# Expert slots in tiles of 128, two tiles of any experts in a pass, and an unrolled last stage

**Profiler page.** How to read it: one execution, slowest core, us unless ns; L and a number is a source line. 1 busy time by engine, 2 the same in 40 slices (tenths; PEclk the granted TensorE clock), 3 DMA queues, 4 the chain that set the end, 5 groups by cost and what they waited for, 6 DMA issues and landing times. The chain is left out here.

```text
span 1570.0 us, 23042 instructions
## 1 busy us (share of the span) xinstructions
PE 1095.8 (70%) x6992; PEld 807.8 (51%) x6992; DVE 1177.0 (75%) x2160; ACT 492.6 (31%) x991; POOL 611.9 (39%) x512
## 2 busy tenths in 40 slices
PE   4516554455307978987578988898978898556665
PEld 3415554344203867876146656665656565344444
DVE  6588997944683788887788786777776877477777
ACT  2426665110045432322013232333232333122221
POOL 0010000009700247775661706070706070877775
PEclk9857888567658998999799999999999999888887
DMA  9015555998233004444235554555554555266664
GB/s 345 21 57 216 213 193 173 289 330 306 83 107 121 1 15 151 170 167 149 90 104 165 163 165 141 164 175 167 151 164 141 164 172 173 91 191 196 200 194 143
DMA packets 254749, 251.98 MB, mean 160 GB/s; under 512 B 19520, under 2 KB 239040, under 8 KB 252608
## 3 DMA queue, kind: packets, MB, share of 16 engines
q1 hardware_dynamic: 207008, 182.87, 37.1%
q10 hardware_dynamic: 35360, 34.35, 7.2%
q0 software_dynamic: 12288, 33.57, 6.8%
HBM read 145.60 MB, written 105.12 MB: 160 GB/s over the span
## 5 line engine op out<-in xcount | busy, mean ns | idle before, releaser
L1716 POOL TENSOR_TENSOR j_acc<-j_acc,j_pr 128x1024 f32<-128x1024 f32 x80 | 189.3, 2366 | 20.8 <-DVEq L1788 9.9
L1582 PE MATMUL j_hp<-j_xT,j_wa 128*128 128x256 f32 x768 | 183.8, 383 | 0.0
L1582 PEld LDWEIGHTS j_hp<-j_xT,j_wa 128*128 128x128 f32 x768 | 147.7, 193 | 27.8 <-issue 8.1
L1889 POOL DMA_INDIRECT m_gt<-slots_out,m_ix x128 | 127.5, 996 | 56.3 <-issue 31.0
L1716 POOL TENSOR_TENSOR j_acc<-j_pr 128x1024 f32<-128x1024 f32 x8 | 18.8, 2352 | 329.1 <-DVEq L1788 329.1
L1104 POOL DMA_INDIRECT slots_in<-g_xr,SIDX x108 | 120.8, 1119 | 38.3 <-issue 32.0
L1607 PE MATMUL j_slot<-K,j_sh 128*128 128x512 f32 x224 | 117.0, 641 | 21.4 <-DVE j_prod L1749 12.0
L1757 DVE TENSOR_REDUCE j_sc<-j_prod 128x32 f32<-128x1024 f32 x104 | 127.7, 1228 | 3.6
L1607 PE MATMUL j_slot<-V,j_sh 128*128 128x512 f32 x224 | 114.1, 624 | 21.2 <-DVE j_pr L1780 16.0
L1656 ACT COPY j_ob<-j_op 128x512 f32<-128x512 f32 x96 | 56.3, 586 | 216.5 <-PE j_op L1594 216.4
L590 PE MATMUL c_vtp<-ident,c_v 128*128 128x128 f32 x256 | 44.6, 347 | 105.1 <-DVE c_v L517 105.1
(11 more groups left out here) (305 smaller groups left out, 2469.5 us busy)
## 6 DMA issues: line engine op xcount, KB each, us to landing
slots_in<-zero SPq DMA_DIRECT2D x24, 1024.0 KB, 5.3
j_xs<-slots_in SPq DMA_DIRECT2D x96, 256.0 KB, 3.2
j_wa<-in_L_ffn_W_dram SPq DMA_DIRECT2D x192, 128.0 KB, 2.7
slots_out<-j_ob ACTq DMA_DIRECT2D x96, 256.0 KB, 2.6
v_powers<-c_v SPq DMA_DIRECT2D x16, 1024.0 KB, 4.0
e_table<-padded_taps SPq DMA_DIRECT2D x32, 512.0 KB, 7.3
e_table<-v_powers SPq DMA_DIRECT2D x32, 512.0 KB, 6.1
j_wb<-in_L_ffn_W_dram SPq DMA_DIRECT2D x96, 128.0 KB, 3.0
```

Of the source, the lines that this page charges most:

```text
L1582: last = pe.matmul(hp[b][:, i, :], WA[b][:, i, d, :], xT[b][:, d, :], start=(d == 0), stop=(d == KD - 1))
L1716: pool.tensor_tensor(dst, first[:], PR[n % NPR][:], ALU.add).then_inc(folded, 1)
L1889: pool.indirect_dma_start(gt[b][:, n, :], None, o_dram, bass.IndirectOffsetOnAxis(ix[b][:, n:n + 1], 0)).then_inc(got[b], 16)
```

**Timings so far.**

| what | value |
|---|---|
| profiled execution, its own time | 1571.74 us |
| its span | 1570.0 us |
| busy in the span: TensorE, VectorE, ScalarE, GpSimd | 70%, 75%, 31%, 39% |
| 960 to 1160 us (experts and attention), busy: TensorE, VectorE | 179.43 us, 158.38 us |
| the same stretch: granted TensorE clock, busy share of the DMA engines | 0.97, 0.56 |
| 1361 to 1570 us (last stage), busy: VectorE, TensorE, GpSimd | 149.29, 130.12, 140.53 us |
| the same stretch: granted clock, DMA share | 0.82, 0.62 |

**Task.**

```python
scores = softmax(xf @ Wg)                      # 32 experts
weights, indices = top_k(scores, 4)            # 4 of 32 for each of 4096 tokens: 16384 pairs
C = 4 * 4 * T // 32                            # at most C = 2048 pairs of one expert are kept
for e in range(32):                            # W1, W3: 256x128, W2: 128x256
    out = (silu(xg @ W1[e]) * (xg @ W3[e])) @ W2[e] * w[:, None]
    y = y.at[tok].add(out)
z = swiglu(xf, Ws1, Ws2, Ws3)                  # shared expert
g = silu(y + z)
fq = elu(q) + 1                                # linear attention beside a sparse one
h = tele + conv + (fq @ kv) / (fq . sum(fk) + 1e-6)
out = x + (xn + h @ Wo) * g
```

**Modification.** Slots are handed out in tiles of 128: 128 + 32 = 160 tiles instead of 96 groups of 256, so 20480 slots instead of 24576. A pass takes two tiles that follow each other, each with an expert of its own: it loads two sets of weights, and `hidden` multiplies 128 columns at a time. There are 80 passes. 20 DMAs clear the slots. The list of each tile's expert, which VectorE builds in the routing stage, grows from 96 to 160 entries. The last stage is written out for each tile: the gathers take their indices from `GIDX` in place and not from a copy, the minimum with zero moves from VectorE to ScalarE (a Relu), and the addition of the normalised rows `xr` moves from VectorE to TensorE (a product with the identity).

```diff
-NGR = T * TOPK // GT + NE
-SLOTS = NGR * GT
+NTL = T * TOPK // P + NE
+NGR = NTL // 2
+SLOTS = NTL * P
+CLEARS = SLOTS // 1024
...
-                ts(ng[:], ng[:], 1.0 / GT, (GT - 1.0) / GT - 0.5 + 0.5 / GT, ALU.mult, ALU.add)
+                ts(ng[:], ng[:], 1.0 / P, (P - 1.0) / P - 0.5 + 0.5 / P, ALU.mult, ALU.add)
...
-                tt(G1[:], c[:].unsqueeze(1).to_broadcast([P, NGR, NE]), ig[:].unsqueeze(2).to_broadcast([P, NGR, NE]),
+                tt(G1[:], c[:].unsqueeze(1).to_broadcast([P, NTL, NE]), ig[:].unsqueeze(2).to_broadcast([P, NTL, NE]),
                    ALU.is_le)
                 link(ve.tensor_reduce(ex[:], G1[:], AX_X, ALU.add))
...
-        WA = [k.sb(f"j_wa{b}", [P, 2, KD, HM]) for b in range(2)]
-        WB = [k.sb(f"j_wb{r}", [P, D]) for r in range(RING)]
+        WA = [k.sb(f"j_wa{b}", [P, 2, 2, KD, HM]) for b in range(2)]
+        WB = [k.sb(f"j_wb{r}", [P, 2, D]) for r in range(RING)]
...
-                    e = sp.value_load(EXP[0:1, bass.ds(g, 1)], min_val=0, max_val=NE - 1)
+                    e = [sp.value_load(EXP[0:1, bass.ds(2 * g + t, 1)], min_val=0, max_val=NE - 1) for t in range(2)]
...
-                    for i, w in enumerate((w1, w3)):
-                        sp.dma_start(WA[b][:, i, :, :], w[bass.ds(e, 1)].rearrange("e (k p) n -> p (e k) n", p=P)
-                                     ).then_inc(wa_in[b], 16)
+                    for t in range(2):
+                        for i, w in enumerate((w1, w3)):
+                            sp.dma_start(WA[b][:, t, i, :, :], w[bass.ds(e[t], 1)].rearrange("e (k p) n -> p (e k) n", p=P)
+                                         ).then_inc(wa_in[b], 16)
...
                     for i in range(2):
-                        for d in range(KD):
-                            last = pe.matmul(hp[b][:, i, :], WA[b][:, i, d, :], xT[b][:, d, :],
-                                             start=(d == 0), stop=(d == KD - 1))
+                        for t in range(2):
+                            own = slice(t * P, (t + 1) * P)
+                            for d in range(KD):
+                                last = pe.matmul(hp[b][:, i, own], WA[b][:, t, i, d, :], xT[b][:, d, own],
+                                                 start=(d == 0), stop=(d == KD - 1))
...
-                    pool.tensor_copy(ix[b][:], GIDX[:, bass.ds(j, 1), :].rearrange("p a n -> p (a n)")
-                                     ).then_inc(ix_ready, 1)
-                    pool.wait_ge(ix_ready, j + 1)
-                    pool.sem_inc(waited, 1)
                     for n in range(TOPK):
                         pool.indirect_dma_start(gt[b][:, n, :], None, o_dram,
-                                                bass.IndirectOffsetOnAxis(ix[b][:, n:n + 1], 0)).then_inc(got[b], 16)
-                by_rings(pool, NJ, step)
+                                                bass.IndirectOffsetOnAxis(GIDX[:, j, n:n + 1], 0)).then_inc(got[b], 16)
...
+                    rows_of(pe, j)
+                    pe.matmul(ap[b][:], ident[:], xr[r][:], start=False, stop=False)
...
+                    act.activation(by_head(ex[b]), heads(Q, j), ACT.Relu, scale=-1.0).then_inc(min_ready, 1)
                     act.wait_ge(min_ready, j + 1)
-                    act.activation(ex[b][:], ex[b][:], ACT.Exp).then_inc(ex_ready, 1)
+                    act.activation(ex[b][:], ex[b][:], ACT.Exp, scale=-1.0).then_inc(ex_ready, 1)
...
-                        total = link(ve.tensor_tensor(s1[b][:], ap[b][:], xr[r2][:], ALU.add))
-                    if has(-1):
-                        low(j + 1, c)
```

More of the change, by code:

```diff
@@ L650, in _ @@
                         store_taps(g - 1)
-                    clear_slots(sp, xs_dram, zero, cleared, 9 + g, 10 + g if g < NG - 1 else 9 + NG - 1)
+                    clear_slots(sp, xs_dram, zero, cleared, min(9 + g, CLEARS), min(10 + g, CLEARS))
                 store_taps(NG - 1)
                 sp.wait_ge(padded, 16)
-                sp.wait_ge(cleared, 16 * (NG - 1))
+                sp.wait_ge(cleared, 16 * (CLEARS - 9))
                 for b in two:
@@ L1014, in stage_projections_and_routing @@
         E, A, B, OH, SL, PR = (K[:, n, :, :] for n in range(6))
-        G1 = K[:, 5:8, :, :].rearrange("p h j e -> p (h j) e")
+        G1 = K[:, 3:8, :, :].rearrange("p h j e -> p (h j) e")
         M8, IF = K[:, 6, :, 0:8], K[:, 7, :, 0:8]
@@ L1018, in stage_projections_and_routing @@
         mx, POS, KEPT = k.sb("h_mx", [P, NJ]), k.sb("h_pos", [P, NJ, TOPK]), k.sb("h_kept", [P, NJ, TOPK])
-        ie, ig = k.sb("h_ie", [P, NE]), k.sb("h_ig", [P, NGR])
+        ie, ig = k.sb("h_ie", [P, NE]), k.sb("h_ig", [P, NTL])
         tri, ones = k.sb("h_tri", [P, P]), k.sb("h_ones", [P, P])
-        ng, sa, sb_, ex = k.sb("h_ng", [P, NE]), k.sb("h_sa", [P, NE]), k.sb("h_sb", [P, NE]), low[0][:, 0:NGR]
+        ng, sa, sb_, ex = k.sb("h_ng", [P, NE]), k.sb("h_sa", [P, NE]), k.sb("h_sb", [P, NE]), low[0][:, 0:NTL]
         bank = [k.ps(f"g_bank{n}", [P, 2 * D]) for n in range(8)]
@@ L1084, in _ @@
                                allow_small_or_imprecise_dtypes=True))
-                link(pool.iota(ig[:], pattern=[[1, NGR]], base=0, channel_multiplier=0,
+                link(pool.iota(ig[:], pattern=[[1, NTL]], base=0, channel_multiplier=0,
                                allow_small_or_imprecise_dtypes=True))
@@ L1337, in _ @@
                 tt(d[:], c[:], ng[:], ALU.subtract)
-                ts(d[:], d[:], float(GT), None, ALU.mult)
+                ts(d[:], d[:], float(P), None, ALU.mult)
                 ts(SL[:], a[:], float(CAP), 4.0 * SLOTS, ALU.is_ge, ALU.mult)
@@ L1525, in load_weights @@
                     b = r % 2
[L1526 removed]
+                    e = [sp.value_load(EXP[0:1, bass.ds(2 * g + t, 1)], min_val=0, max_val=NE - 1) for t in range(2)]
                     if first < 2:
                         sp.wait_ge(h_ready, g - 1)
[L1530 to L1532 removed]
+                    for t in range(2):
+                        for i, w in enumerate((w1, w3)):
+                            sp.dma_start(WA[b][:, t, i, :, :], w[bass.ds(e[t], 1)].rearrange("e (k p) n -> p (e k) n", p=P)
+                                         ).then_inc(wa_in[b], 16)
                     if first < 1:
                         sp.wait_ge(o_ready, g - RING + 1)
[L1536 removed]
+                    for t in range(2):
+                        sp.dma_start(WB[r][:, t, :], w2[bass.ds(e[t], 1)].rearrange("e p n -> p (e n)")
+                                     ).then_inc(wb_in[r], 16)
                 for n, j in enumerate(range(SENT_EARLY, NJ)):
@@ L1575, in hidden @@
                     pe.wait_ge(xT_ready, g + 1)
-                    pe.wait_ge(wa_in[b], 32 * (g // 2) + 32)
+                    pe.wait_ge(wa_in[b], 64 * (g // 2) + 64)
                     if g >= 2:
@@ L1588, in outputs @@
                     pe.wait_ge(gate_ready, g + 1)
-                    pe.wait_ge(wb_in[r], 16 * (g // RING) + 16)
+                    pe.wait_ge(wb_in[r], 32 * (g // RING) + 32)
                     if g >= 1:
@@ L1593, in outputs @@
                     for t in range(2):
-                        last = pe.matmul(op[:, t, :], gate[b][:, t * P:(t + 1) * P], WB[r][:], start=True, stop=True)
+                        last = pe.matmul(op[:, t, :], gate[b][:, t * P:(t + 1) * P], WB[r][:, t, :], start=True, stop=True)
                     last.then_inc(o_ready, 1)
@@ L1805, in stage_mix1 @@
         cT = [k.sb(f"m_cT{b}", [P, KD, P]) for b in ring]
-        ix = [k.sb(f"m_ix{b}", [P, TOPK], U32) for b in ring]
         gt = [k.sb(f"m_gt{b}", [P, TOPK, D]) for b in ring]
@@ L1813, in stage_mix1 @@
         hT = [k.sb(f"m_hT{b}", [P, KD, P]) for b in two]
-        s1 = [k.sb(f"m_s1{b}", [P, D]) for b in two]
         th = [k.sb(f"m_th{b}", [P, D]) for b in two]
@@ L1822, in stage_mix1 @@
         rows_in, got = [k.sem(f"m_rows_in{b}") for b in ring], [k.sem(f"m_got{b}") for b in ring]
-        ix_ready, vl, stored = k.sem("m_ix_ready"), k.sem("m_vl"), [k.sem(f"m_stored{b}") for b in two]
+        vl, stored = k.sem("m_vl"), [k.sem(f"m_stored{b}") for b in two]
         min_ready, ex_ready, fq_ready, qp_ready = (k.sem(f"m_{n}_ready") for n in ("min", "ex", "fq", "qp"))
@@ L1827, in stage_mix1, with rows_of @@
         res_ready = k.sem("m_res_ready")
-        waited = k.sem("m_waited")
         def heads(a, j):
[L1831 to L1844, removed]
+            return a[:, :, j, :]
         def by_head(a):
             return a[:].rearrange("p (h d) -> p h d", h=NH)
+        def rows_of(eng, j):
+            eng.wait_ge(rows_in[j % RING], 48 * (j // RING) + 48)
         with nc.Block() as block:
@@ L1876, in _ @@
             def _(pool):
-                def step(j, b, first):
-                    if not first:
-                        pool.wait_ge(got[b], 4 * TOPK * (j - b))
-                        pool.sem_inc(waited, 1)
+                for j in range(NJ):
+                    b = j % RING
```

(168 more changed lines are left out.)

24 lines of the change are left out of this document (removed).

**Estimate beforehand.** The prediction took TensorE, alternating with VectorE, as the fuller engine in the experts and attention stage and GpSimd as pacing the last stage; 35 + 27 - 3 = 59 us gave 1520 us, 1493 to 1552 us 8 times in 10.

**Outcome.** The kernel now needs 4.0% less time.

The changed kernel takes 1513.26 us (median of four runs, 1512.15 to 1518.76), the kernel before 1578.32 us beside it. The ratio is 0.9599, with a 95% interval from 0.9564 to 0.9633: 65 us, or 4.0%, faster. The profiled executions are 1512.15 and 1571.74 us, 60 us apart.

What follows compares the result with a forecast made beforehand.

Steps and rivals of the forecast that it cites:

- the stage would shorten by 35 us, by way of TensorE: Stage of experts and attention: 35 us taken as what comes out of TensorE's 43 us less work.
- TensorE's 43 us: Stage of experts and attention: TensorE's work falls from 346 to 303 us, 80 passes at 3.79 us each.
- VectorE's 42 us of waiting for its copies: Stage of experts and attention: VectorE stood 42.0 us before the score products alone, limiting how much of 43 us comes out.
- a gate product less for each pass that isn't there: Stage of experts and attention: VectorE loses sixteen gate products; no time was given for them.
- the doubled weight loads cost nothing: Expert passes: weight bytes per pass double, but passes lie further apart, so nothing was counted.
- The way to a slower kernel that the prediction named: Weights and tokens late on one queue: 1 us waiting per pass, 43 us lost, about 1633 us; slower had chance 0.04.
- the last stage would give 27 us: Last stage, paced by GpSimd's gathers: index copy and wait go, 0.85 us a tile, 27 us over 32 tiles.
- the longer list costs 4 us: Routing stage: the longer list of experts costs VectorE some 4 us, an estimate.
- fewer clears give a microsecond or two: Clearing of slots: four fewer clearing DMAs give back a microsecond or two.
- The sum of 59 us: Whole kernel: 35 + 27 - 3 = 59 us less, so about 1520 us.

**Why the prediction was right.**

**The main cause.** The kernel became 4.0% faster (ratio 0.9599) because the stage of experts and attention makes 80 passes where it made 96. The kernel before with nothing altered but 80 groups for 96 (and four clears and a sixth of the list of experts fewer, and with pairs beyond the 80 groups left out, if there are any) had a ratio of 0.9606 to the kernel before; its stage fell from 612.9 to 548.5 us. That it equals the whole change is a coincidence: it has neither the price of two sets of weights nor the gain of the last stage. The slots in tiles of 128 alone, which also make 80 passes but with two sets of weights in each, gave 0.9713 and a stage of 562 us. The last stage gave the rest of the change, some 18 us.

**That the stage would shorten by 35 us, by way of TensorE.** The direction was right and the size too small: it shortened by 49 us. The step that failed is the one that let the gain come only through TensorE's 43 us and VectorE's 42 us of waiting for its copies. TensorE's time does count; it was busy 38 us less, where 43 were forecast. With products left out of the kernel before, so that TensorE was busy 486 us for 520, the stage fell by 26 us; with dead products added to the changed kernel, 508 us for 482, it rose by 11. By those two slopes the 38 us are worth between 16 and 29 of the 49 us. The rest goes with the number of passes: the kernel before with products left out and the changed kernel keep TensorE busy almost alike (486 and 482 us), and the stage with 80 passes is 23.5 us shorter than that with 96, although it bears the doubled loads. Three terms make up this difference. VectorE's wait for the silu was 17.8 us before, 15.6 with TensorE relieved at 96 passes, 2.5 after the change, 1.5 with TensorE loaded again at 80 passes. VectorE's busy time, with a gate product less for each pass that isn't there, is 6 us shorter; the prediction named these products and gave them no price. Its wait for the exponentials is 5 us shorter (16.0 and 11.0 us; it was 23.0 before, so this one goes with TensorE's load as well). The waits on ScalarE stood in the same view as the 42 us and were not counted. Why the silu's wait goes with the passes was read from the plan and the timeline, and not tested: most of it lay on six passes that the plan of 96 crowds against their gate products. No run kept 96 passes and spread them otherwise.

**That the doubled weight loads cost nothing.** Not quite. Against 80 passes with single loads the changed stage is 15 us longer. TensorE is 10 us busier there, which by the slopes above makes 4 to 7 us, an estimate. The rest fits the loads, since TensorE's weight loads wait 18.5 us for tokens, where the single loads left none; the two were not taken apart. The way to a slower kernel that the prediction named, weights and tokens late on one queue, did not come at 80 passes, but it is near: with 96 passes of doubled loads TensorE waited 91 us for tokens, and the kernel took 1597.38 us although TensorE had less to do than before.

**That the last stage would give 27 us.** The mechanism was right, the size too large: 21 us in the two traces, some 18 by the times. GpSimd does set the pace: the gathers written out in place, with all other engines as before, gave 0.9878 alone (13 to 25 us). The mis-sized term is the gather itself, which was taken to stay at its length: its mean went from 0.996 to 1.048 us, which over 128 gathers takes back 6.7 us of the 27. Three more traces with the gathers in place bear this out: with mean gathers of 1.076, 1.085 and 1.119 us the last stage was 17, 16 and 10 us shorter than before, and 27 us less 128 times the growth gives 17, 16 and 11.

**That the longer list costs 4 us, and fewer clears give a microsecond or two.** The list's two large operations went from 6.7 to 11.0 us. No gain from the clears can be seen in a part of the kernel whose length scatters by 7 us between traces of the same code.

The sum of 59 us came close to the measured 65 (60 in the two traces) partly by luck, because the errors go against each other: 14 us too little in one stage, 6 to 9 too much in the other, and ahead of both 10 us lost in the traces where 3 were forecast, a difference of the size of that part's scatter.

**What to carry to other kernels.**

Where two engines hand work to each other in a fixed order, count the waits on the third engine between them as well as the work: 16 passes fewer removed a wait on ScalarE's silu (17.8 to 2.5 us) that relief of TensorE left at 15.6. Look where the fixed plan crowds the passes, for most of that wait lay on six of 96. Before loads are doubled, add up what the issuing queue needs for one pass (here some 5 us at the least for seven DMAs) and set it beside the time between passes (6.2 us at 80 passes, 6.1 at 96 with TensorE waiting): what is issued last is what comes late. And cheaper than packing two experts into a pass may be to ask how many passes the data need at all, where pairs beyond them can be ruled out.

**What the hardware showed that was not expected.**

A gather on GpSimd takes longer when it meets certain operations of VectorE. In the timeline of the changed kernel's last stage (start us, us, instruction, idle before):

```profile
1425.49 0.95 POOL L1879 DMA_INDIRECT m_gt<-slots_out,GIDX  x1 [0.30 <-issue]
...
1426.41 0.48 DVE L1976 SCALAR_TENSOR_TENSOR m_z<-m_gt,WK,m_z 128x256 f32<-128x256 f32 x1
...
1426.74 1.31 POOL L1879 DMA_INDIRECT m_gt<-slots_out,GIDX  x1 [0.30 <-issue]
1426.80 0.42 DVE L2017 SCALAR_TENSOR_TENSOR m_th<-m_th,m_z 128x256 f32<-128x256 f32 x1
...
1427.34 0.42 DVE L2020 SCALAR_TENSOR_TENSOR m_th<-m_th,m_ap 128x256 f32<-128x256 f32 x1
```

The gather beside the run of `m_z` and `m_th` takes 1.31 us, the one before it 0.95. Of the 128 gathers that the timeline lists there, the 30 that meet `m_th<-m_th,m_z` take 1.26 us in the mean, the other 98 take 0.99. The length depends on when they meet: in the 19 gathers where `m_th<-m_th,m_z` begins between 0.09 us before and 0.31 us after the gather's begin, the gather ends 1.24 to 1.25 us after that operation's begin each time, and so takes 1.15 to 1.56 us. That looks like a gather held up until VectorE is past a certain point, and not like two that share a rate. The 20 gathers that meet another operation with two inputs in SBUF, the sums `m_h<-K,m_h`, and not `m_th<-m_th,m_z`, take 0.97 us, so two inputs alone don't explain it. The Trainium skill, in "SBUF — State Buffer", section "SBUF: two separate sides", says that VectorE and GpSimd share a pair of ports to SBUF, which one of them holds for a whole instruction, and names VectorE operations with two SBUF inputs among those that take it from a GpSimd operation that reads SBUF. The stretched gathers fit that in part; the unstretched ones beside `m_h` don't. No run here moved these operations apart, so the cause was not settled.
